# Edge records loaded and prepared in seven parts beside the send pass; sorted messages loaded by SP and GpSimd in turn

**Profiler page.** How to read it: one execution, slowest core, us unless ns; L and a number is a source line. 1 busy time by engine, 2 the same in 40 slices (tenths; PEclk the granted TensorE clock), 3 DMA queues, 4 the chain that set the end, 5 groups by cost and what they waited for, 6 DMA issues and landing times.

```text
span 3936.4 us, 55031 instructions
## 1 busy us (share of the span) xinstructions
PE 2949.5 (75%) x10862; PEld 1828.6 (46%) x10863; DVE 2190.2 (56%) x7119; ACT 680.9 (17%) x1769; POOL 1507.7 (38%) x1736
## 2 busy tenths in 40 slices
PE   2105777775777877777768887777777899999998
PEld 1103444443444644444456676653333576555754
DVE  5705666663444358888878888867777100453002
ACT  0001222220001322222210000013554000353000
POOL 0004777771000047777747777720000122001443
PEclk6557888888998988888866767756778999999999
DMA  2122222224664134443433333331333354101887
GB/s 91 35 20 62 102 99 101 100 101 125 179 179 123 43 83 106 107 107 106 103 66 103 102 103 103 104 39 51 124 123 119 114 149 145 34 1 64 278 272 234
DMA packets 338969, 423.06 MB, mean 107 GB/s; under 512 B 182634, under 2 KB 256560, under 8 KB 338518
## 3 DMA queue, kind: packets, MB, share of 16 engines
q0 software_dynamic: 94512, 295.27, 25.1%
q1 hardware_dynamic: 208024, 120.68, 11.1%
q10 hardware_dynamic: 36238, 4.74, 0.8%
HBM read 312.03 MB, written 112.79 MB: 108 GB/s over the span
## 4 chain that ended last, share of the span: by engine, by line
PE 31%; DVE 9%; issue 3%; POOL 3%; DMA 3%; ACT 1%; DVEq 0%; ACTq 0%; POOLq 0%
PE PSA L836 14%; PE PSA L958 5%; PE PSA L800 4%; POOL G L428 3%; DVE S L1505 3%; PE PSA L1014 2%; DMA G<-tab_v,srci 2%; DVE S L1506 1%; PE PSA L959 1%; PE PSA L1016 1%; PE PSA L795 1%; DMA G<-tab_k,srci 1%; PE PSA L1051 1%; DVE acc L1233 1%; DVE work L1433 1%
## 5 line engine op out<-in xcount | busy, mean ns | idle before, releaser
L428 POOL DMA_INDIRECT G<-tab_k,srci x448 | 425.9, 951 | 644.1 <-DMA tab_v<-KV 507.9
L446 POOL DMA_DIRECT2D G<-tab_A x375 | 201.5, 538 | 1100.7 <-PE PSA L836 629.5
L418 POOL DMA_INDIRECT tab_m<-G,posi x448 | 436.4, 974 | 469.7 <-DVE G L1253 436.2
L854 PE MATMUL PSA<-ident,oh 128*128 128x128 f32 x896 | 312.2, 349 | 327.1 <-DVE oh L1222 324.0
L428 POOL DMA_INDIRECT G<-tab_v,srci x448 | 438.9, 980 | 174.8 <-issue 110.4
L958 PE MATMUL PSA<-work,oh 128*128 128x256 f32 x896 | 421.0, 564 | 51.0 <-DVE work L1433 37.6
L592 ACT COPY ohT<-PSA 128x128 f32<-128x128 f32 x896 | 237.6, 265 | 1178.4 <-PE PSA L854 1146.8
L1222 DVE TENSOR_SCALAR oh<-iota_f,dstl 128x128 f32<-128x128 f32 x1344 | 407.2, 304 | 5.2 <-DVE near L1354 0.7
L854 PEld LDWEIGHTS PSA<-ident,oh 128*128 128x128 f32 x896 | 146.5, 164 | 567.3 <-DVE oh L1222 541.8
L863 PE MATMUL PSA<-X,ohT 128*128 x896 | 362.2, 496 | 50.5 <-DVE G L1251 40.7
L913 PE MATMUL PSA<-Q,ohT 128*128 x896 | 364.3, 499 | 16.8 <-DVE gru L1325 9.0
(11 more groups left out here) (314 smaller groups left out, 4018.8 us busy)
## 6 DMA issues: line engine op xcount, KB each, us to landing
G<-tab_A POOLq DMA_DIRECT2D x375, 320.0 KB
G<-tab_m SPq DMA_DIRECT2D x448, 129.0 KB, 2.2
tab_A<-G SPq DMA_DIRECT2D x125, 320.0 KB, 2.1
WT<-tab_m SPq DMA_DIRECT2D x544, 1.0 KB
tab_m<-G,posi POOLq DMA_INDIRECT x448, 2.5
G<-tab_k,srci POOLq DMA_INDIRECT x448, 2.8
G<-tab_v,srci POOLq DMA_INDIRECT x448, 2.8
rec<-tab_rec ACTq DMA_DIRECT2D x224, 6.5 KB, 1.8
```

Source lines behind the costliest of these rows:

```text
L418: pool.indirect_dma_start(tab_m[0:E, :], bass.IndirectOffsetOnAxis(ap=posi[:, t:t + 1], axis=0), G[:, t % GR, :MW], None, bounds_check=E - ...
L428: pool.indirect_dma_start(G[:, t % GR, :p.w], None, p.table, bass.IndirectOffsetOnAxis(ap=srci[:, t:t + 1], axis=0)).then_inc(p.rows[t % G ...
L854: pe.transpose(PS[r % 2][:, 0:P], oh[:, r, :], ident[:, :]).then_inc(s_(name + "_ohT"), 1)
```

**Starting point.**

| | us |
|---|---|
| median of 3 runs | 3943.06 |
| profiled execution, device time | 3938.15 |
| its span on the core | 3936.4 |
| PE busy in the span | 2949.5 |
| DVE busy | 2190.2 |
| POOL busy | 1507.7 |
| ACT busy | 680.9 |

**Reference program.**

```python
x = _layernorm(x + _L0(x, src, dst, edge_weight, W0, b0))   # messages w_e * x[dst_e], summed over src_e; @ W0.T + b0
x = _layernorm(x + _L1(x, edge_attr_8, Wq, Wk, Wv, Wo, src, dst))  # 8-head attention over the edges
x = _layernorm(x + _L2(...))   # sum of x[src] + relation vector per target, then a GRU cell
x = _layernorm(x + _L3(...))   # two graph convolutions (adjacency as a dense matrix), two dense layers
```

**Patch.**

- Loading the records is SP's alone, in code written out, and counted in two semaphores, `rec_in[0]` and `rec_in[1]`, for parts of CH = 64 tiles in turn. From the third part on SP waits until the part two before has landed. ACT loads none.
- DVE prepares a part at a time (`places`): part 0 ahead of the send pass, part c + 1 inside the pass, behind tile 64c + 48. The eight operations on a part are those of before on 64 columns; two are issued without a wait for each other. DVE's send pass is written out instead of a loop. POOL waits for `places` once per part.
- In the take pass SP loads the even buffers and POOL the odd ones, in a hardware loop of its own with its own reading of the table. Odd buffers count in the semaphores that the scatters used, so the start counts become a list.
- The initial 32 of `pv.used` is added by PE ahead of the maxima's products instead of behind them.

```diff
+CH = 64
 ...
+        rec_in = [s_(f"rec_in{k}") for k in range(2)]
 ...
+        taken = [sem(f"taken{u}") for u in range(U // 2)]
+        p0.ring, p0.rows = U, [ROWS[u] if u % 2 else taken[u // 2] for u in range(U)]
 ...
-            pool.wait_ge(s_("places"), 1)
             for t in range(T):
+                if t % CH == 0:
+                    pool.wait_ge(s_("places"), t // CH + 1)
 ...
+            for r in range(GR):
+                pool.wait_ge(pm.rows[r], 16 * (T // GR))
+            with pool.Fori(0, TURNS) as i:
+                first = loaded(ET.Pool, as_row[1], Step(i * U, 0), E)
+                for u in range(1, U, 2):
+                    pool.wait_ge(p0.used, i * U + (u + 1 + AHEAD - U))
+                    pool.dma_start(G[:, u, 0:MW], tab_m[bass.ds(first[u], P), :]).then_inc(p0.rows[u], 16)
 ...
-            rec_loads(sp, ET.SP, 0, TURNS // 2)
+            for c in range(T // CH):
+                if c > 1:
+                    sp.wait_ge(rec_in[c % 2], 16 * CH * (c // 2))
+                for t in range(c * CH, (c + 1) * CH, U):
+                    first = loaded(ET.SP, as_row[0], t, E)
+                    for u in range(U):
+                        sp.dma_start(column(rec, t + u, RECW, 0, RECW), tab_rec[bass.ds(first[u], P), :]
+                                     ).then_inc(rec_in[c % 2], 16)
 ...
-                for u in range(U):
+                for u in range(0, U, 2):
                     sp.wait_ge(p0.used, i * U + (u + 1 + AHEAD - U))
                     sp.dma_start(G[:, u, 0:MW], tab_m[bass.ds(first[u], P), :]).then_inc(p0.rows[u], 16)
 ...
-            act.wait_ge(rec_out, 64)
-            act.wait_ge(v_set, 3)
-            rec_loads(act, ET.Activation, TURNS // 2, TURNS)
 ...
             pe.wait_ge(s_("m_near"), GROUPS + 1)
+            pe.sem_inc(pv.used, AHEAD)
 ...
-            pe.sem_inc(pv.used, AHEAD)
             turn_shares(0)
 ...
-            dve.wait_ge(rec_in, 16 * T)
+            def places(c):
+                dve.wait_ge(rec_in[c % 2], 16 * CH * (c // 2 + 1))
+                k = slice(c * CH, (c + 1) * CH)
 ...
+            places(0)
 ...
+            def next_places(t, r, turn):
+                if t % CH == CH - 16 and t // CH + 1 < T // CH:
+                    places(t // CH + 1)
+
             dve.sem_inc(pm.added, PR)
-            staged(dve, T, GR, (4, onehot(s_("send_1h"))), (0, message))
+            piped(T, (4, onehot(s_("send_1h"))), (0, message), (0, next_places), size=GR)
```

More of the change, by code:

```diff
@@ L343, in gnn_kernel @@
         wt_t, wt_c = s_("wt_t"), s_("wt_c")
-        recs_done, rec_out, rec_in = s_("recs_done"), s_("rec_out"), s_("rec_in")
+        recs_done, rec_out = s_("recs_done"), s_("rec_out")
+        rec_in = [s_(f"rec_in{k}") for k in range(2)]
+        assert T % CH == 0
         v_set, pe_set = s_("v_set"), s_("pe_set")
@@ L372, in gnn_kernel @@
         pv = Pass("vals", tab_v, D)
[L373 to L378, removed]
+        taken = [sem(f"taken{u}") for u in range(U // 2)]
+        p0.ring, p0.rows = U, [ROWS[u] if u % 2 else taken[u // 2] for u in range(U)]
+        landed = [0] * GR
+        for p in (pm, p0, pk, pv):
+            p.base = [0 if p is p0 and r % 2 == 0 else landed[r] for r in range(GR)]
+            for r in range(p.ring):
+                if p is not p0 or r % 2:
+                    landed[r] += 16 * (T // p.ring)
+        ab_in, in_base = ROWS[0:NA], landed[0:NA]
+        b_out, out_base = taken, 16 * (T // U)
         def wait_old(eng, sem_, count):
@@ L387, in settle, with loaded @@
             eng.sem_inc(passed, 1)
+        def loaded(eng, row, t, most):
+            _, values = nc.values_load_multi_w_load_instructions(column(row, t, 1, 0, U), engines=[eng],
+                                                                 bass_reorder=False)
+            return [v.with_bounds(min_val=0, max_val=most) for v in values]
         @block.gpsimd
@@ L450, in _ @@
             chunks(2)
[L452 to L456, removed]
         class Tiles:
@@ L467, in at @@
                 return self.held[r % U]
-        def rec_loads(eng, name, begin, end):
-            with eng.Fori(begin, end) as i:
-                first = loaded(name, as_row[0], Step(i * U, 0), E)
-                for u in range(U):
-                    eng.dma_start(column(rec, Step(i * U, u), RECW, 0, RECW),
-                                  tab_rec[bass.ds(first[u], P), :]).then_inc(rec_in, 16)
         @block.sync
@@ L821, in take @@
                     settle(pe)
-                    pe.wait_ge(p0.rows[r], p0.base + t // U * 16 + 16)
+                    pe.wait_ge(p0.rows[r], p0.base[r] + t // U * 16 + 16)
                     pe.matmul(PSA[:, bass.ds(slot, D)], oh[:, r, :], G[:, r, 0:D], start=False, stop=True,
@@ L1203, in _ @@
             dve.sem_inc(s_("b_cnt"), 1)
-            dve.wait_ge(rec_in, 16 * T)
             dve.wait_ge(v_set, 3)
[L1206 to L1213, removed]
-            link(dve.memset(posi[:, T:], 0))
-            link(dve.tensor_copy(posi[:, 0:T], rec3[:, :, R_POS]))
-            link(dve.tensor_copy(srci[:, 0:T], recf3[:, :, R_SRC]))
-            dve.sem_inc(s_("places"), 1)
+            link(dve.memset(posi[:, T:], 0))
+            def places(c):
+                dve.wait_ge(rec_in[c % 2], 16 * CH * (c // 2 + 1))
+                k = slice(c * CH, (c + 1) * CH)
+                link(dve.tensor_tensor(dstl[:, k], dstl[:, k], recf3[:, k, R_DST], ALU.add))
+                link(dve.tensor_scalar(small_t[:, k], dstl[:, k], 0.0, None, ALU.is_ge))
+                link(dve.scalar_tensor_tensor(small_t[:, k], dstl[:, k], float(P), small_t[:, k], ALU.is_lt, ALU.mult))
+                link.put(dve.tensor_tensor(recf3[:, k, R_BIAS:], recf3[:, k, R_BIAS:],
+                                           small_t[:, k, None].to_broadcast([P, CH, H]), ALU.mult))
+                link.put(dve.tensor_copy(srci[:, k], recf3[:, k, R_SRC]))
+                link.join()
+                link(dve.tensor_scalar(small_t[:, k], small_t[:, k], -float(NOEDGE), float(NOEDGE), ALU.mult, ALU.add))
+                link(dve.tensor_tensor(rec3[:, k, R_POS], rec3[:, k, R_POS], small_t[:, k], ALU.add))
+                link(dve.tensor_copy(posi[:, k], rec3[:, k, R_POS]))
+                dve.sem_inc(s_("places"), 1)
+            places(0)
             def onehot(ready):
@@ L1268, in onehot_src @@
             def onehot_src(t, r, turn):
-                dve.wait_ge(p0.rows[r], turn * 16 + (p0.base + 16))
+                dve.wait_ge(p0.rows[r], turn * 16 + (p0.base[r] + 16))
                 dve.wait_ge(p0.used, t + (AHEAD + 1 - U))
@@ L1321, in product @@
                 dve.wait_ge(s_("keys_sel"), t + (1 + U))
-                dve.wait_ge(pk.rows[r], turn * 16 + (pk.base + 16))
+                dve.wait_ge(pk.rows[r], turn * 16 + (pk.base[r] + 16))
                 dve.wait_ge(s_("keys_red"), t + 1)
@@ L1431, in weigh @@
                 dve.wait_ge(pv.used, t + (1 + AHEAD - 4))
-                dve.wait_ge(pv.rows[r], turn * 16 + (pv.base + 16))
+                dve.wait_ge(pv.rows[r], turn * 16 + (pv.base[r] + 16))
                 dve.tensor_tensor(work[:, r % 4, 0:D].rearrange("p (h d) -> p h d", h=H),
```

**Estimate beforehand.** Three stages were taken as bound in turn by the records' return, POOL's scatters and SP's load issuing. 3938.15 - 114 (records) - 60 (take pass) - 12 (vals pass) = 3752 us, range 3700 to 3832.

**Outcome.** New time over old: 0.961, so faster.

The changed kernel takes 3786.66 us, median of four runs (3776.87 to 3795.55); the kernel before, run beside it, 3943.07 (3930.35 to 3945.79). The ratio is 0.961, with a 95% interval from 0.958 to 0.964. The profiled execution after took 3787.5 us, 150.7 less than the 3938.15 of the profiled execution before, where the forecast's sum had 186.

The account below looks back on a forecast made before the run.

Parts of the forecast that it names:

- Records: Start of the send pass: first one-hot at 218.8 us instead of 332.88, 114 us earlier (107 to 117).
- Take pass: Loads split between SP and POOL: 0.61 us a tile, 277.6 us against 337.1, 60 us less.
- the forecast's own sign of error: Take pass: its term is wrong if the pass is over 308 us or under 250.
- POOL's half: Take pass: POOL's four loads per 8 tiles cost 4 x 0.85 + 1.3 = 4.7 us, 0.59 a tile.
- one buffer's round: Take pass: POOL's 0.3, landing 2.4, one-hot 0.35, wake-up 0.3, PE's 0.56: 3.9 us per 8 tiles, 0.49 a tile.
- The 0.30 ahead of a scatter: POOL's idle time ahead of each send-pass scatter, taken as 0.30 us ahead of each take-pass load.
- PE's 0.56: Take pass: PE takes 1.13 us for two tiles, so 0.56 was counted for PE in a buffer's round.
- the two signs that the forecast named for a wrong take term: Take pass: POOL's spacing within a group of four, or a DMA share near 1, would say why.
- the first rival: Take pass: POOL's loads become the bound, 0.76 us a tile, 347 us, total 3822 or 3838; chance 0.17.
- The port rule: Take pass: each POOL load would wait for a DVE one-hot of 0.35 us, and the pass would gain nothing.
- Vals pass: Gathers released where the maxima begin: gather 16 issued 13.0 us earlier, 12 us taken, bounds 0 and 13.
- If the total is off with these right, a later stage has changed: Whole kernel: sign for a wrong total with the listed signs right; length by stage shows which later stage changed.

**Why the prediction was right or wrong.**

The total, 3786.66, lies inside the stated range (3700 to 3832) and 1.7 us above the part of it that the forecast gave to itself (3725 to 3785).

**Records: right, step by step.** First one-hot at 216.60 (forecast 218.8), preparation 2.64 us (2.5), scatters (793.3 - 221.5) / 447 = 1.279 apart (1.27), the last at 793.3 ("ending near 797"). The parts are hidden, as the forecast said. What was 2 us early is SP's 64 loads: the first operation of the preparation starts at 213.96 and not at 216.3.

**Take pass: right in direction, wrong in size.** The pass took 304.5 us, not 277.6; by the forecast's own sign of error (over 308 us) the term just stands. Of four limits the forecast took POOL's half as the largest, at 0.59 a tile, and one buffer's round as 3.9 us per 8 tiles, 0.49. The runs turn that order round. POOL's half is 0.45, and the round is what decides: paired over the 448 tiles of the trace after, in medians, POOL needs 0.65 from PE's last product to the start of the next load (forecast 0.3), 3.08 from there to the one-hot (2.7 for landing and wake-up), and 1.33 to PE's last product (0.91 for one-hot and products). That is 5.06 us, 0.63 a tile; SP's buffers come to 5.09. The pass ran at (1096.9 - 796.6) / 447 = 0.672 a tile, 5.37 per 8 tiles. In means POOL's three steps are 0.73, 3.15 and 1.48, 5.36 in all, so the 0.3 above the medians is some longer rounds.

That the three steps add up to the pace would hold whatever the limit is, because a buffer's load comes round once in 8 tiles. What singles out the round is that hardly a load waits for its engine once its buffer is free: SP starts 218 of 220 loads within 0.2 us of the buffer's release, and POOL 196 of 220 within 0.67. And sixteen buffers took 68 us off the pass.

Each of the three steps is mis-sized for a reason that the trace before could have shown. The 0.30 ahead of a scatter is POOL's idle time ahead of an instruction, not the time from a release to it. Landing was worked out from a gather of the vals pass; with SP's loads the trace before has 2.45 us from load to one-hot in the median. PE's 0.56 is the distance between two tiles in a row, not the time from a one-hot's start to its tile's last product, which less the one-hot's 0.35 is 0.93 there. What could not be read from it is landing under two loading engines: SP's own is 2.6 us after the change, and 2.2 with SP alone, eight buffers and the same DMA share of 0.68, so the share does not explain it; the cause stays open. Neither of the two signs that the forecast named for a wrong take term (POOL's spacing, a DMA share near 1) gives the reason.

The sum, 0.61 a tile, came nearer to 0.67 than its parts deserved, and that is luck: POOL's half was too high and the round too low. The pass of 347 us in the first rival should be 346 by its own terms, which changes nothing.

**The port rule is not seen here.** POOL's 224 loads last 536 ns at the minimum and in the median while DVE makes 448 one-hots. One-hots ran during 169 of these loads and during none of the other 55, and the median is 536 for both. Of the 220 rounds of POOL's buffers, 212 have 0.5 to 1 us between PE's last product and the next load: in 183 of these a one-hot ran within that time, in 29 none, and the median is 0.649 us for both. These one-hots hold no load up, and the rival with POOL as the bound fell. By the Trainium skill, "SBUF — State Buffer", section "SBUF: two separate sides", a load from POOL would have to stand behind certain VectorE operations; the trace does not show it for these. No run here tries other VectorE operations in this pass.

**Vals pass: 9 to 10 of the 12 us** (9.5 by stage, 8.7 by undoing it). POOL's first gather is released where the maxima begin, sixteen stand ahead of the first sum, and gather 16 comes 0.28 us after that sum's end. It is 30.72 us behind the first product of the maxima (1845.15), where the earlier trace rows have 43.96: 13.2 earlier, as forecast at 13.0. By the last sum 9.5 of it are left. What the rest is lost to was not followed; PE's clock, named in the forecast, is 0.72 over this stage (0.71 before).

**What the forecast left out.** "If the total is off with these right, a later stage has changed": the dense stretch was 12 us longer after, in work that the change doesn't touch. Two traces of the kernel before already differ there by 7.7, and after, at 0.96, it had the clock of the longer of the two. In the seven changed kernels of the experiments it is 865.6 to 870.7 us long, 1 to 6 more than in the longer trace of before. In all ten traces the stretch less PE's busy time is 30 to 33 us: what differs is how long the same 3004 matmuls keep PE busy, 824 us at a granted clock of 0.97 up to 840 at 0.95. Whether the change has a part in the lower clock, two traces of before can't tell; it stays open.

Of the 35 us that the sum was short of, the take pass has 27.6, the dense stretch 12 and vals 2.5; records and the untouched stages between the passes gave some 7 back.

**What to carry to other kernels.**

When a load is split over two engines to halve its issuing, add up one buffer's round next (release to issue, issue to use under the new load on DMA, use to release) and divide by the number of buffers. If that is above the new issue time, the buffers set the pace, and the second engine pays in full only with more of them: here the split alone took 19 us off the pass, eight more buffers alone nothing (328.0 us against 326.4), and both together 87. A block of loads and preparation that a long paced pass waits for can be cut into parts, and its first part alone then decides; the others hide wherever the pass's slowest engine leaves the preparing engine waiting.

**What the runs showed of the hardware that was not expected.**

The same SP loop of loads took 0.745 us a load in one program and 0.712 in another in which it stands at another place (0.743 again in the second trace of the first). From the release of a buffer to the start of the load POOL took 0.65 to 0.67 us in 196 of 220 cases, where SP took 0.17 to 0.18 in 218. Plain loads on POOL with an address from a register follow each other at 0.666, where six with fixed addresses stand 0.55 apart. One and the same 129 KB load from SP landed in 2.2 us (median) with SP alone and in 2.6 with POOL loading too, both at a DMA share of 0.68; with 16 buffers, at 0.85, in 3.4.
